# Three constant loads moved from SyncE's queue to ScalarE's

**Trace summary.** How to read it: one execution, slowest core, us unless ns; L and a number is a source line. 1 busy time by engine, 2 the same in 40 slices (tenths; PEclk the granted TensorE clock), 3 DMA queues, 4 the chain that set the end, 5 groups by cost and what they waited for, 6 DMA issues and landing times.

```text
span 346.1 us, 7806 instructions; the slowest of 8 cores (340.6 to 346.1 us)
## 1 busy us (share of the span) xinstructions
PE 302.9 (88%) x2424; PEld 141.0 (41%) x2424; DVE 236.4 (68%) x384; ACT 194.8 (56%) x371; POOL 108.4 (31%) x101
## 2 busy tenths in 40 slices
PE   0009989798998999999998999999999998999994
PEld 0005433343554444444444444444444443444441
DVE  1148167598957878688476959394958777598634
ACT  0526564877885385453557475656657473665620
POOL 0008457483000264515600223223140502402253
PEclk9999999999999999999999999999999999999999
DMA  7999999829995758887597966556565647266533
GB/s 123 299 209 273 192 267 285 292 87 164 165 133 104 119 158 140 168 184 167 179 212 84 138 183 115 144 124 139 135 146 136 143 77 101 46 153 85 132 91 122
DMA packets 80600, 53.76 MB, mean 155 GB/s; under 512 B 70576, under 2 KB 72624, under 8 KB 80048
## 3 DMA queue, kind: packets, MB, share of 16 engines
q1 hardware_dynamic: 79984, 49.07, 63.3%
q0 software_dynamic: 576, 4.19, 7.4%
HBM read 29.92 MB, written 8.39 MB: 111 GB/s over the span
## 4 chain that ended last, share of the span: by engine, by line
PE 73%; DMA 14%; SPq 3%; issue 3%; DVE 3%; POOL 2%; ACT 2%; DVEq 0%; ACTq 0%; POOLq 0%
PE P_A L680 68%; DMA s_bf<-wffnT 6%; DMA at_sb<-wqkv 5%; PE P_C L705 2%; PE P_C L736 2%; SPq L282 1%; POOL wqkv_sb L363 1%; DMA PT_sb<-E_sb 1%; SPq L291 1%; DMA qT_sb<-qkn 1%; DVE qkn L416 1%; DVE wmean_sb L477 1%; ACT sq_sb L531 0%; PE P_T L689 0%; POOL wmean_sb L360 0%
## 5 line engine op out<-in xcount | busy, mean ns | idle before, releaser
L680 PE MATMUL P_A<-wqkv_sb,xnT 128*128 128x512 bf16 x768 | 173.8, 379 | 5.4 <-DVE sumsq L405 1.7
L680 PEld LDWEIGHTS P_A<-wqkv_sb,xnT 128*128 128x128 bf16 x768 | 72.6, 98 | 91.7 <-issue 8.0
L372 POOL TENSOR_TENSOR s_bf<-s_bf,g_sb 128x512 bf16<-128x512 bf16 x30 | 35.8, 1193 | 184.7 <-DVE s_bf L471 157.7
L405 DVE TENSOR_REDUCE sumsq<-sq_sb 128x8 f32<-128x512 f32 x64 | 43.4, 679 | 41.1 <-ACT sq_sb L531 35.6
L680 PE MATMUL P_A<-wfs_sb,xnT 128*128 128x512 bf16 x256 | 59.7, 383 | 3.0 <-DVE qkn L416 3.0
L680 PE MATMUL P_A<-wproj_sb,at_sb 128*128 128x512 bf16 x256 | 58.2, 379 | 0.0
L531 ACT ACTIVATE sq_sb<-P_A 128x512 f32<-128x512 f32 x64 | 37.8, 592 | 26.9 <-PE P_A L680 23.8
L416 DVE TENSOR_TENSOR qkn<-P_A,rstd 128x512 bf16<-128x512 f32 x64 | 43.4, 681 | 2.6 <-ACT rstd L543 2.5
L680 PEld LDWEIGHTS P_A<-wfs_sb,xnT 128*128 128x128 bf16 x256 | 24.3, 99 | 31.9 <-issue 5.0
L680 PEld LDWEIGHTS P_A<-wproj_sb,at_sb 128*128 128x128 bf16 x256 | 24.9, 98 | 29.9
L378 POOL TENSOR_TENSOR x_sb<-s_bf,x_sb 128x512 f32<-128x512 bf16 x30 | 35.2, 1174 | 3.7
(11 more groups left out here) (57 smaller groups left out, 212.8 us busy)
## 6 DMA issues: line engine op xcount, KB each, us to landing
x_sb<-x SPq DMA_DIRECT2D x16, 512.0 KB, 4.3
y<-x_sb SPq DMA_DIRECT2D x15, 512.0 KB, 3.0
stage<-wffnT SPq DMA_DIRECT2D x5, 512.0 KB, 12.1
stage<-wqkv SPq DMA_DIRECT2D x4, 512.0 KB, 21.7
wqkv_sb<-wqkv POOLq DMA_DIRECT2D x2, 1024.0 KB, 13.7
wproj_sb<-wproj POOLq DMA_DIRECT2D x2, 1024.0 KB, 19.2
v_sb<-v_sb SPq DMA_DIRECT2D x32, 64.0 KB, 2.1
kT_sb<-wqkv SPq DMA_DIRECT2D x3, 512.0 KB, 15.1
```

Source lines behind the costliest of these rows:

```text
L372: ins = gpsimd.tensor_tensor(out=s_bf[t % 2][:, c], in0=s_bf[t % 2][:, c], in1=g_sb[t % NG][:, c], op=ALU.mult)
L405: return vector.tensor_reduce(out=sumsq[t % RS][:, i * 8:(i + 1) * 8], in_=sq_sb[slot_sq[(g, t)]][:, :].rearrange("p (h d) -> p h d", d=64 ...
L680: ins = tensor.matmul(out=P_A[bank_a[(n, t)]][:, :], lhsT=src[:, k * 128:(k + 1) * 128], rhs=w[:, k * 512:(k + 1) * 512], start=(k == 0), ...
```

**Timings so far.**

| what | before |
|---|---|
| time, median of three runs | 346.46 us |
| the profiled execution | 347.8 us |
| its span, slowest core (core 1) | 346.1 us |
| spans of the eight cores | 340.6 to 346.1 us |
| PE, DVE, ACT, POOL busy | 302.9, 236.4, 194.8, 108.4 us |
| PE share of the chain that ended last | 73% |
| DMA share of that chain | 14% |
| granted clock of TensorE, all cores | 0.997 to 1.000 |
| queue q1 / queue q0, moved | 49.07 MB / 4.19 MB |

**Reference program.**

```python
xn = _layernorm(x, axis=-1)                       # eps 1e-5
s  = attention(xn, W_qkv, ln_gamma, ln_beta, W_proj, b_proj)
g  = silu(xn @ sign(weight).T)
x  = x + s * g

def attention(x, ...):                            # windows of 64 tokens, 16 heads of 64
    q, k, v = split(x @ W_qkv)
    q = _layernorm(q, ln_gamma, ln_beta)          # over the 64 of a head
    k = _layernorm(k, ln_gamma, ln_beta)
    attn = softmax((q * SCALE) @ k.T)
    return (attn @ v) @ W_proj + b_proj
```

**Patch.** The step `c.0` is taken out of SyncE's list, and its three loads become the first instructions of ScalarE's block. Nothing else changes: same bytes, same semaphores, same waits.

```diff
 SP_ORDER = """
-x.0 stf.0 stf.2 stf.3 x.1 x.2 stq.3 stf.1 c.0 stq.0 x.3 stq.2 stq.1 stq.7 stq.4 stf.4 stq.6 stq.5 stf.7 stq.8 stq.10
+x.0 stf.0 stf.2 stf.3 x.1 x.2 stq.3 stf.1 stq.0 x.3 stq.2 stq.1 stq.7 stq.4 stf.4 stq.6 stq.5 stf.7 stq.8 stq.10
...
-                elif t == 0:
-                    sync.dma_start(out=cst[:, :], in_=cst_d).then_inc(cst_loaded, 16)
-                    sync.dma_start(out=eye[:, :], in_=eye_d).then_inc(eye_loaded, 16)
-                    sync.dma_start(out=gb4[:, :], in_=gb4_d).then_inc(gb_loaded, 16)
...
         @block.scalar
         def _(scalar):
+            scalar.dma_start(out=cst[:, :], in_=cst_d).then_inc(cst_loaded, 16)
+            scalar.dma_start(out=eye[:, :], in_=eye_d).then_inc(eye_loaded, 16)
+            scalar.dma_start(out=gb4[:, :], in_=gb4_d).then_inc(gb_loaded, 16)
+
             def e_sg(p):
```

**Effect.** New time over old: 0.9956, so close to no change.

The changed kernel takes 345.04 us (median of 21 runs) against 346.37 us for the kernel before in the same call: ratio 0.9956, 95% interval 0.9939 to 0.9973, some 1.5 us (0.0044 x 346.4). Now and then one die of the chip is granted a lower clock; such runs are left out of every ratio.

A forecast was written before the change was run, and what follows sets the result against it. It took two limits to bound the kernel: TensorE's start, partly held by constants, and the chain of weight loads. 1.6 us gained less 1.2 given back left 0.4, so likeliest 346.0 us, range 344.5 to 347.4.

The forecast's parts named there:

- the side that was given 0.38: Whole kernel: faster by over 0.2%, chance 0.38; within 0.2% had 0.37, slower 0.25.
- TensorE's start, forecast 1.6 us sooner: Kernel start: with constants early, tile 0's Sign, Ln, Exp and normalization take some 2.5 us; TensorE starts near 24.7 us.
- The failed step: Wait before the gate products: TensorE comes some 1 us sooner and waits longer, giving back 1.2 of 1.6 us.
- into a full queue: Later loads: SyncE issues them about 2 us sooner, but DMA engines are nearly full from 9 to 60 us.
- the forecast's own mechanism: Gate products: an earlier TensorE meets weights landing no sooner and waits longer; 1.2 us given back.
- The row that carried the step: Profile before, TensorE's timeline: it stood 2.55 us before the products with the gate weights, until 63.90 us.
- The forecast's way to slower: GpSimd's 1 MB value-weight load comes 2 to 3 us sooner, delays the at_sb piece about 1 us; chain ends at 347.4 us.

**Why the prediction was right in its range and wrong in its sum.**

The forecast put TensorE's start 1.6 us sooner, took 1.2 us of that to be lost again in a wait for gate weights, and so came to 0.4 us gained, 346.0 us. The measured 345.04 us lies inside its range of 344.5 to 347.4 us, on the side that was given 0.38. The sum was too small: 0.4 us gained against about 1.5 us measured.

**Main cause.** The gain comes where two things meet: the first Ln of the x tiles no longer waits for constants that stood behind eight large loads, so that TensorE starts sooner, and SyncE's queue no longer carries the small loads. With both, the gate piece (a 512 KB load into s_bf, issued near 40 us, whose Sign TensorE later waits behind) lands at 55.8 us instead of 57.7, and the sooner start is kept. In the means of the eight cores, one profile of each kernel, the first Ln moves from 22.26 to 18.39 us, TensorE's start from 26.21 to 25.70, the first products for q from 38.03 to 36.96 (1.07 us), and the gate products, the last ones that wait for such weights, from 62.20 to 61.17: 1.03 us, the larger part of the 1.5.

Taking away one of the two at a time loses most of the gain or all of it. Early Ln with three spare loads still in SyncE's queue: ratios 0.9978 (0.9957 to 1.0000) and, with ScalarE's loads issued behind the first x tile, 1.0016 (0.9981 to 1.0051); the gate piece landed at 58.6 and 58.8 us. Free queue with the first Ln made to wait again: 1.0016 (0.9991 to 1.0041) and, behind the first x tile, 0.9972 (0.9942 to 1.0002); gate piece at 57.4 and 57.3. Both together: 0.9956 (0.9939 to 0.9973) and, behind the first x tile, 0.9948 (0.9926 to 0.9970); gate piece at 55.8 and 56.3. In each of the first two pairs one interval still overlaps with those of both together; pooled, with weights by the inverse square of their half-widths, the three cases are 0.9988, 0.9998 and 0.9953, each within 0.0013 to 0.0019. Two limits remain: the spare loads add three to the small loads, so those runs loaded the queue more than before the change, and with the Ln late TensorE started 0.6 us later than before the change, not level with it. So what each of the two would give alone is not known, nor whether they need each other or merely add.

**TensorE's start, forecast 1.6 us sooner, came 0.51 us sooner in the mean** (1.38 us on the core whose rows the forecast had read, 26.32 to 24.94). The way was right: Sign, Ln, Exp and normalization of tile 0 stand between. Two sizes were off. The piece that the Sign reads was taken to land by about 22 us; it landed at 21.99 before, but at 22.81 after. With the three loads issued only behind the first x tile it landed at 22.28 and TensorE started at 25.22; two more such runs had it at 22.27 and 22.76, so how much the small loads at the head of the line cost it is not certain. And from Sign to TensorE it takes 2.8 us (22.89 to 25.70), not 2.5; the rows of the kernel before had that already (23.52 to 26.32).

**The failed step is the 1.2 us given back at the gate products.** Nothing was given back: 1.07 us gained at the first q products, 1.03 at the gate products. The forecast held that the gate piece would land when it had, since the bytes ahead of it were the same and SyncE's two microseconds went "into a full queue". It was issued 0.4 us later than before (40.1 against 39.7) and landed 1.9 us sooner, and the Sign that reads it waited 0.13 us in the mean instead of 0.32. Where the start was early and the queue loaded with spare loads, the forecast's own mechanism appeared: that Sign waited 0.70 and 0.80 us, and in the second of these runs TensorE started 1.06 us sooner and was 0.5 us later at the gate products than before.

How the piece came to land sooner is shown in part. The early Ln also starts loads that the forecast did not count: the next pieces for two buffers (kT_sb and E_sb) are issued at 24.1 and 24.5 us instead of 27.8 and 28.2, because their readers are done sooner. With the spare loads they went out as early (23.8 to 24.7), and the gate piece landed late all the same. SyncE's time for issuing does not explain it by itself: the first six loads behind the old place went out 0.7 to 1.5 us sooner, but the pieces among them for PT_sb, at_sb and a_sb landed 0.3 to 0.4 us later than before. To 40 us the four profiles with SyncE's queue free moved 227 to 235 GB/s a core in the mean, and the four with small loads in it 219 to 225. At 232 against 225 GB/s that is 0.28 MB by 40 us, or 1.2 us of loading. The two ranges are only 2 GB/s apart, single cores spread from 212 to 247, and by 60 us a free queue with a late Ln was at 251 and 246 GB/s against 246 before; so a rate that the queue alone would give is not shown. The Trainium skill, page "DMA: Bandwidth & Descriptors", section "Issuing engines are not separate DMA queues", says that issuing on several engines saves only time on the sequencer. These profiles neither bear that out nor refute it.

**The row that carried the step was not typical.** The 2.55 us that TensorE waited before the gate products were read on the slowest core of one run. Five of its eight cores waited 0.59 or 0.60 us there, as most still do after the change, and reached the gate products 0.5 us sooner in the mean; the three that had waited longer reached them 2.0 us sooner. Which cores lag varies from run to run, so part of that 2.0 us is chance.

**The forecast's way to slower did happen, and was small.** GpSimd's 1 MB load of value weights is issued at 24.98 instead of 27.66 us (means), 2.7 us sooner as foreseen, and the piece in at_sb, which the forecast saw delayed by it, lands at 29.18 instead of 28.76: 0.4 us later, not 1. The piece two behind it, in s_bf, lands 4.4 us later (36.0 against 31.6), but the load that follows it in that buffer goes out only 0.4 us later.

**A part of the gain at the first q products was not worth time by itself.** In the profile before, a GpSimd subtraction and a VectorE normalization collided on six of eight cores (2.5 us instead of 0.81), in the changed one on two. Held apart in the kernel before, with SyncE's queue as it was, the first q products came 0.8 us sooner on the four cores whose granted clock was 1.00 to 60 us, the gate piece landed no sooner (58.0 us), and the ratio was 1.0010 (0.9989 to 1.0030).

Open: why the freed queue brings the gate piece sooner when the Ln is early, and the last 0.5 us, which come after the gate products and were not traced; scatter between cores there is over 1 us.

**What to carry to other kernels.**

Small constants that the first instructions need should not stand behind the bulk: here they stood behind eight large loads, and ScalarE's own queue brought them early. Look also at what they do to the queue they leave, and to the very first large load when they are put ahead of it. Where two limits run side by side (a start and a stream of weights), a change that eases one is worth little; ask of each experiment which of the two it moved. An earlier start also empties buffers sooner, and so moves the loads that wait for them. Read a wait on all cores before building a sum on it, since the slowest core of one run is an extreme.

**What the runs showed that was not expected.**

In every profile one core of each pair ran ahead of the other. Before, to 60 us: 254 and 235, 237 and 253, 240 and 260, 233 and 258 GB/s; which of the two leads varies. The slower ones reach the gate products later (62.97 against 61.44 us before; 64.75 against 60.70 us with early Ln and spare loads behind the first x tile), and in every profile the slowest core, which sets the metric, is one of them. The Trainium skill, page "HBM Reference", section "Specifications (TRN2)", says that the two cores of an HBM domain share its bandwidth. These profiles show uneven rates within a pair; that the sharing is the reason is not shown.

A load of 1 KB is not quick in company: cst, issued first of all on its queue at 1.06 us, landed 6.5 us later, eye (32 KB) 10.6 and gb4 (2 KB) 12.9 us after issue (changed kernel, core 0). In the three profiles where these loads stood at the head, the first x tile was seen at 5.9 to 6.2 us in the mean, in the three with them behind it at 4.95 to 5.2.

The DMA engines' share of busy time is no measure of their rate: over the same 60 us it was 0.93 on a core that moved 221 GB/s and 0.94 on one that moved 266.

A VectorE normalization that takes 0.81 us alone took 2.50 us beside a GpSimd instruction of 1.90 us that started 0.05 us after it, and ended 0.55 us after that. The Trainium skill, page "SBUF — State Buffer", section "Who interferes with whom", has VectorE and GpSimd share a pair of ports under an exclusive lock: in VectorE's two-port modes the second to come is blocked for the whole instruction. The times agree with that, though by the starts recorded here VectorE came first, and no row shows which mode it ran in.
